# A two-block transformer kernel: second quad's layer norm, context remainders, last kernel's quantisation and row loads moved to other places

**Profile.** The page is one execution under the profiler, slowest core; times in us unless marked ns, Lnnn a source line. Parts: engine busy times, 40 slices in busy tenths (PEclk is TensorE's granted clock), DMA queues, the critical chain, the costliest instruction groups (busy, mean ns, idle before and its releaser), DMA issues.

```text
span 454.0 us, 6039 instructions
## 1 busy us (share of the span) xinstructions
PE 397.0 (87%) x2034; PEld 319.3 (70%) x2034; DVE 282.5 (62%) x510; ACT 191.4 (42%) x487; POOL 193.4 (43%) x173
## 2 busy tenths in 40 slices
PE   3869699699679999699998989999999999998731
PEld 1358588258558888688887878878888888886520
DVE  3645937843944455535546746768687777787664
ACT  1707222135311122135448746566666565653100
POOL 1677953705570000004934423334646554654322
PEclk9969899699989999999999999999999999999885
DMA  8997344104324479598995849383757576320201
GB/s 309 394 410 237 128 130 162 49 35 123 132 90 131 139 215 399 176 288 267 317 346 179 206 108 215 99 210 89 192 124 209 136 191 165 90 65 20 61 24 46
DMA packets 42541, 78.37 MB, mean 173 GB/s; under 512 B 4240, under 2 KB 28816, under 8 KB 40848
## 3 DMA queue, kind: packets, MB, share of 16 engines
q1 hardware_dynamic: 41824, 76.56, 55.3%
q10 hardware_dynamic: 688, 1.44, 1.0%
HBM read 45.48 MB, written 29.36 MB: 165 GB/s over the span
## 4 chain that ended last, share of the span: by engine, by line
PE 70%; DVE 12%; DMA 6%; ACT 5%; POOL 4%; issue 2%; SPq 1%; POOLq 0%; ACTq 0%; DVEq 0%
PE psum L85 13%; PE psum L87 13%; PE psum L86 13%; PE psum L1356 5%; PE psum L1385 4%; PE psum L1383 4%; PE psum L1384 4%; DMA q_t<-q_scratch 3%; PE psum L1240 2%; PE psum L1277 2%; PE psum L1275 2%; PE psum L1276 2%; DMA k_raw<-in_kernel_w 2%; PE psum L1226 2%; DMA cs<-in_ctx 1%
## 5 line engine op out<-in xcount | busy, mean ns | idle before, releaser
L498 POOL TENSOR_TENSOR probs<-probs,small_all 128x1024 f32<-128x1024 f32 x32 | 60.7, 1896 | 78.5 <-DVE small_all L984 78.5
L678 ACT ACTIVATE probs<-psum,small_all 128x256 f32<-128x256 f32 x128 | 59.3, 486 | 3.9 <-DVE small_all L977 3.9
L687 ACT CAST p_t<-psum 128x512 fp32r<-128x512 f32 x64 | 34.5, 591 | 38.6 <-PE psum L1356 38.6
L996 DVE TENSOR_TENSOR o_t<-psum,o_t 96x512 fp32r<-96x512 f32 x32 | 22.0, 686 | 44.4 <-ACT o_t L694 44.1
L85 PE MATMUL psum<-hid_hi,q_hi 128*128 128x512 f32 x96 | 39.1, 408 | 5.2 <-POOL q_lo L472 5.2
L908 DVE SCALAR_TENSOR_TENSOR stage<-psum,stage 128x512 fp32r<-128x512 f32 x24 | 16.5, 689 | 40.6 <-ACT stage L647 40.6
L1383 PE MATMUL psum<-o_w_hi,o_t 128*128 128x512 f32 x96 | 41.2, 429 | 0.0
L977 DVE TENSOR_REDUCE small_all<-psum 128x4 f32<-128x1024 f32 x32 | 38.9, 1214 | 3.6 <-PE psum L87 3.0
L989 DVE TENSOR_TENSOR p_t<-psum,p_t 128x512 fp32r<-128x512 f32 x64 | 40.9, 679 | 0.0
L647 ACT ACTIVATE stage<-psum 128x512 fp32r<-128x512 f32 x24 | 14.4, 601 | 60.6 <-PE psum L87 46.6
L85 PE MATMUL psum<-k_t,q_t 96*128 96x256 f32 x128 | 37.6, 294 | 1.2 <-DMA q_t<-q_scratch 1.2
(11 more groups left out here) (156 smaller groups left out, 992.5 us busy)
## 6 DMA issues: line engine op xcount, KB each, us to landing
q_t<-q_scratch SPq DMA_DIRECT2D x8, 1536.0 KB, 12.2
q_scratch<-stage SPq DMA_DIRECT2D x24, 384.0 KB, 4.0
v_scratch<-stage_v SPq DMA_DIRECT2D x16, 384.0 KB, 2.4
k_t<-k_scratch SPq DMA_DIRECT2D x8, 768.0 KB, 6.2
val<-v_scratch SPq DMA_DIRECT2D x8, 768.0 KB, 4.6
k_scratch<-stage SPq DMA_DIRECT2D x12, 384.0 KB, 3.0
q_raw<-in_w_q SPq DMA_DIRECT2D x6, 512.0 KB, 15.0
q_scratch<-stage SPq DMA_DIRECT2D x24, 128.0 KB, 5.2
```

The source lines that it names most:

```text
L498: nc.gpsimd.tensor_tensor(probs[j % 3][:], probs[j % 3][:], rinv[j % 2][:].unsqueeze(2).to_broadcast([P, G, 2 * P]), ALU.mult)\
L678: ins = nc.scalar.activation(probs[j % 3][:, h, :], scores(j)[:, h, :], ACT.Exp, bias=neg_max[j % 2][:, h:h + 1], accum_out=rsum[j % 2][:, ...
L687: nc.scalar.copy(p_t[j % 2][:, HI, c, :], bank(PT_BANK[c])).then_inc(pt_hi, 1)
```

**Starting point.**

| what | value |
|---|---|
| median of three runs | 460.18 us |
| the profiled execution's own time | 456.12 us |
| its span in the trace | 454.0 us |
| mean granted TensorE clock | 0.957 |
| busy: TensorE, VectorE, ScalarE, GpSimd | 397.0, 282.5, 191.4, 193.4 us |
| share of the chain that ended last: TensorE, VectorE, DMA, ScalarE, GpSimd | 70, 12, 6, 5, 4% |

**Task.**

```python
x = x + _L0_xattn_ref(_layernorm(x), ctx, ctx, Wt, Wp, Wg, Wz, gn_w, gn_b)  # per group: sum(p*g) * (Wz Wt ctx), group norm
x = x + _L0_ffn_ref(_layernorm(x), weight_q, fp8_scales, bias)              # x @ (weight_q * scales).T + bias
x = x + _L1_xattn_ref(_layernorm(x), ctx, Wq, Wk, Wv, Wo)                   # 16 heads of 96, 4 KV heads, ctx and x as keys
x = x + _L1_ffn_ref(_layernorm(x), kernel, bias)                            # fake_quant(xq @ kq + bq)
# _fake_quant(kernel, 8, axis=0): scale = max|kernel| of a column / 127; round(clip(kernel / scale)) * scale
```

**Patch.** Seven things change place or shape. The second quad's row statistics and layer norm (`x_statistics(2)`, `(3)`, `normalise(2)`, `(3)`) stand right behind the first group variance on VectorE, with their roots on GpSimd moved too. The remainders of the second quad's context move from GpSimd to the same place on VectorE, and their casts on ScalarE ahead of the first projection; `z_sb` moves to the place of `ln_t` for this. The query weights' casts and remainders come earlier but for the last. The last kernel (`k_raw`) is loaded to the place of the first dense weights as soon as these are free, its maxima are taken in two halves, and its quantisation stands between the second quad's projections, from the query projections on. The rows and contexts of the first stage are loaded batch by batch, the constants in two parts, the second quad's context quads ahead of the dense weights. The first key, query and value loads of the second stage wait for other things, and the later ones are issued one or two heads earlier. The arithmetic is the same. The diff, without the hunks that only follow from it:

```diff
...
@@ -145,14 +145,14 @@
                        for n, at, dt in (("hid_raw", 0, F32), ("hid_lo", 0, F32R), ("hid_hi", 8, F32R)))
-    z_sb = place("z_sb", 175, [P, QUAD, D])
+    z_sb = place("z_sb", 136, [P, QUAD, D])
     stage = [place(f"stage{i}", 183 + 4 * i, [P, QUAD, 2, P], F32R) for i in range(SLOTS)]
...
     kernel_scale, bias_q = place("kernel_scale", 203, [P, D]), place("bias_q", 205, [P, D])
-    k_raw, k_max, k_diag = (place("k_raw", 151, [P, KC, D]), place("k_max", 159, [P, D]),
-                    place("k_diag", 161, [P, 2, D]))
+    k_raw, k_max, k_diag = (place("k_raw", 120, [P, KC, D]), place("k_max", 128, [P, D]),
+                    place("k_diag", 130, [P, 2, D]))
...
@@ -239,9 +240,9 @@
     def _(sp):
-        def rows_in(dst, src, i, arrived):
-            sp.dma_start(dst[:, columns(pair(i)), :], src[columns(pair(i))].rearrange("b p d -> p b d"))\
-                .then_inc(arrived[i], 16)
+        def rows_in(dst, src, batches, arrived):
+            for b in batches:
+                sp.dma_start(dst[:, b, :], src[b]).then_inc(arrived[b], 16)
@@ -285,7 +286,8 @@
             else:
-                sp.wait_ge(ffn_mm, B)
+                sp.wait_ge(kernel_done, 1)
+                sp.wait_ge(spread, 2)
             sp.dma_start(q_t[b % 2][:].bitcast(F32), q_dram[b]).then_inc(qt_in[b % 2], 16)
@@ -303,7 +305,7 @@
             else:
-                sp.wait_ge(kernel_done, 1)
+                sp.wait_ge(proj_mm, Q_END[0])
             sp.dma_start(val[b % 2][:].bitcast(F32), v_dram[b]).then_inc(v_in[b % 2], 16)
@@ -332,22 +334,19 @@
-        rows_in(xs, x, 0, x_in)
-        rows_in(xs, x, 1, x_in)
+        rows_in(xs, x, quad(0), x_in)
         for u in range(KV_UNITS):
...
         context_in(0, 1)
-        rows_in(xs, x, 2, x_in)
-        rows_in(xs, x, 3, x_in)
-        rows_in(cs, ctx, 2, c_in)
-        rows_in(cs, ctx, 3, c_in)
+        rows_in(xs, x, quad(1), x_in)
+        context_in(1, 0)
+        context_in(1, 1)
         sp.dma_start(ffn_sb[:], ffn_w.rearrange("(k p) n -> p k n", p=P)).then_inc(ffn_in, 16)
...
         sp.dma_start(ffn_bias_sb[:], ffn_bias.partition_broadcast(P)).then_inc(fbias_in, 16)
-        context_in(1, 0)
-        context_in(1, 1)
+        rows_in(cs, ctx, quad(1), c_in)
         query_weights(0, Q_UNITS)
@@ -360,6 +359,8 @@
         spill(KV_END[0] + 6, KV_END[0] + 7)
+        sp.wait_ge(ffn_mm, B)
+        sp.dma_start(k_raw[:], kernel_w.rearrange("(k p) n -> p k n", p=P)).then_inc(kernel_in, 16)
         sp.wait_ge(x2_stored, 16 * B)
@@ -368,7 +369,6 @@
         spill(KV_END[0] + 10, Q_END[0])
-        sp.dma_start(k_raw[:], kernel_w.rearrange("(k p) n -> p k n", p=P)).then_inc(kernel_in, 16)
         spill(Q_END[0], Q_END[0] + 2)
@@ -379,9 +379,8 @@
         load_q(1)
-        spill(KV_END[1] + 4, KV_END[1] + 6)
         load_v(0)
-        spill(KV_END[1] + 6, N_PROJ)
+        spill(KV_END[1] + 4, N_PROJ)
         load_v(1)
@@ -389,13 +388,13 @@
                 j = b * KV + g
+                if g == 1 and b + 2 < B:
+                    load_k(b + 2)
+                    load_q(b + 2)
                 if j >= 1:
                     move(j - 1)
-                if g == 1 and 1 <= b and b + 1 < B:
+                if g == 0 and 1 <= b and b + 1 < B:
                     load_v(b + 1)
-                if g == 2 and b + 2 < B:
-                    load_k(b + 2)
-                    load_q(b + 2)
                 if g == 3 and b >= 3:
...
@@ -471,12 +470,6 @@
                     .then_inc(split[LO], 1)
-
-        def context_low(i, half):
-            pool.wait_ge(ctx_split[HI], 2 * i + half + 1)
-            at = slice(2 * half, 2 * half + 2)
-            nc.gpsimd.tensor_tensor(hid_lo[i][:, at], hid_raw[i][:, at], hid_hi[i][:, at].bitcast(F32),
-                                    ALU.subtract).then_inc(ctx_split[LO], 1)
@@ -530,25 +523,23 @@
         ln_root(2, ln0_mv, ln0_rstd)
+        ln_root(3, ln0_mv, ln0_rstd)
         dense_scaled()
         ln_root(0, ln1_mv, ln1_rstd)
-        context_low(1, 0)
         ln_root(1, ln1_mv, ln1_rstd)
-        context_low(1, 1)
         dense_low()
...
         ln_root(1, lat_mv, lat_rstd)
-        ln_root(3, ln0_mv, ln0_rstd)
-        low(q_split, q_raw, q_hi, q_lo, 1, 2)
         sums(4, B)
+        low(q_split, q_raw, q_hi, q_lo, 1, 4)
         group_moments(1)
         group_affine(1)
-        low(q_split, q_raw, q_hi, q_lo, 2, 4)
+        low(q_split, q_raw, q_hi, q_lo, 4, 5)
         ln_root(2, ln1_mv, ln1_rstd)
         ln_root(3, ln1_mv, ln1_rstd)
-        low(q_split, q_raw, q_hi, q_lo, 4, Q_UNITS)
+        low(q_split, q_raw, q_hi, q_lo, 5, Q_UNITS)
         biases(4, B)
@@ -582,8 +573,6 @@
         def context_high(i):
-            if i == 1:
-                act.wait_ge(y_out, QUAD)
             for half in range(2):
@@ -701,10 +690,12 @@
-        act.dma_start(consts_sb[:], consts).then_inc(const_in, 16)
-        for i in range(2):
-            act.dma_start(cs[:, columns(pair(i)), :], ctx[columns(pair(i))].rearrange("b p d -> p b d"))\
-                .then_inc(c_in[i], 16)
+        act.dma_start(consts_sb[:, 0:2 * P], consts[:, 0:2 * P]).then_inc(wz_in, 16)
+        for b in range(2):
+            act.dma_start(cs[:, b, :], ctx[b]).then_inc(c_in[b], 16)
+        act.dma_start(consts_sb[:, 2 * P:6 * P + 2], consts[:, 2 * P:6 * P + 2]).then_inc(const_in, 16)
+        for b in range(2, QUAD):
+            act.dma_start(cs[:, b, :], ctx[b]).then_inc(c_in[b], 16)
         act.wait_ge(wzt_mm, 1)
@@ -715,11 +706,11 @@
         nc.scalar.copy(ident16[:], ident)
+        context_high(1)
         projected(0, 1)
...
         dense_high()
-        context_high(1)
         projected(4, CTX_END[0])
@@ -728,24 +719,21 @@
         projected(CTX_END[0] + 2, CTX_END[0] + 3)
-        high(q_split, q_in, q_raw, q_hi, 1, 2)
+        high(q_split, q_in, q_raw, q_hi, 1, 3)
         projected(CTX_END[0] + 3, CTX_END[0] + 4)
...
         turned_high("l", 2, 4)
+        high(q_split, q_in, q_raw, q_hi, 3, 5)
         p_copy(4, 8)
...
         projected(CTX_END[1], CTX_END[1] + 1)
-        high(q_split, q_in, q_raw, q_hi, 2, 3)
+        high(q_split, q_in, q_raw, q_hi, 5, 6)
         projected(CTX_END[1] + 1, CTX_END[1] + 2)
-        high(q_split, q_in, q_raw, q_hi, 3, 4)
         y_normal(1)
-        for u in range(4, Q_UNITS):
-            projected(CTX_END[1] + u - 2, CTX_END[1] + u - 1)
-            high(q_split, q_in, q_raw, q_hi, u, u + 1)
-        projected(CTX_END[1] + 4, KV_END[0])
+        projected(CTX_END[1] + 2, KV_END[0])
         for b in range(4, B):
@@ -753,11 +741,10 @@
             turned_high("l", b, b + 1)
+        kernel_diagonals()
         projected(KV_END[0] + 11, Q_END[0])
-        projected(Q_END[0], Q_END[0] + 6)
-        kernel_diagonals()
-        projected(Q_END[0] + 6, KV_END[1] + 2)
         kernel_scale_copy()
+        projected(Q_END[0], KV_END[1] + 2)
         for u in range(O_UNITS):
...
@@ -910,11 +897,13 @@
-        def kernel_maxima():
-
-            ks.done(nc.vector.memset(k_ones[:], 1.0))
-            v.wait_ge(kernel_in, 16)
-            nc.vector.tensor_reduce(k_max[:], k_raw[:].rearrange("p k n -> p n k"), AX.X, ALU.max,
+        def kernel_maxima(half):
+
+            at = slice(half * D // 2, (half + 1) * D // 2)
+            if half == 0:
+                ks.done(nc.vector.memset(k_ones[:], 1.0))
+                v.wait_ge(kernel_in, 16)
+            nc.vector.tensor_reduce(k_max[:, at], k_raw[:, :, at].rearrange("p k n -> p n k"), AX.X, ALU.max,
                                     apply_absolute_value=True).then_inc(kmax_ready, 1)
@@ -1064,8 +1053,13 @@
         group_variance(0)
+        context_low(1, 0)
+        context_low(1, 1)
         x_statistics(2)
+        x_statistics(3)
         projected(1, 2)
+        normalise(2, ln0_rstd, ln0_done)
+        normalise(3, ln0_rstd, ln0_done)
         projected(2, 3)
@@ -1093,11 +1087,8 @@
         normalise(1, lat_rstd, lat_done)
-        x_statistics(3)
         projected(CTX_END[0] + 4, CTX_END[0] + 5)
         turned_low("l", 2, 4)
-        normalise(2, ln0_rstd, ln0_done)
-        normalise(3, ln0_rstd, ln0_done)
         weigh(4, 8)
@@ -1132,24 +1123,24 @@
         normalise(3, lat_rstd, lat_done)
+        bias_quantised()
+        kernel_maxima(0)
         for b in range(4, B):
...
             turned_low("l", b, b + 1)
+            if b == 5:
+                kernel_maxima(1)
+            if b == 6:
+                kernel_scales()
         projected(KV_END[0] + 11, Q_END[0])
-        bias_quantised()
+        kernel_scaled(0, 2)
         projected(Q_END[0], Q_END[0] + 1)
-        kernel_maxima()
-        projected(Q_END[0] + 1, Q_END[0] + 5)
-        kernel_scales()
-        projected(Q_END[0] + 5, KV_END[1] + 1)
-        kernel_scaled(0, 2)
-        projected(KV_END[1] + 1, KV_END[1] + 2)
         kernel_scaled(2, 4)
-        projected(KV_END[1] + 2, KV_END[1] + 3)
+        projected(Q_END[0] + 1, Q_END[0] + 2)
```

(31 more changed lines are left out.)

**Outcome.** The edit cost 0.83% of the run time.

The kernel after took 462.06 us, the median of 20 runs, and the kernel before 458.78 us in 20 runs of its own: a ratio of 1.0083, 95% interval 1.0053 to 1.0112. The change made the kernel slightly slower, where 446 us had been forecast. The profiled execution of after took 459.98 us, with a span of 458.1 us (before: 456.12 and 454.0).

The account below looks back on a forecast made before the run. Through the first stage and projections the kernel was taken as bound by TensorE's in-order products, each wait adding to the end. 6.5 + 3.3 + 3.5 + 0 + 1 = 14.3 off 460.18 gave about 446 us, range 438 to 455.

Parts of the forecast that it names:

- the norm: Second quad's first products: the 4.5 us wait for its layer norm and an estimated 2 us of slow clock go, 6.5.
- the query remainders: First query projection: half of GpSimd's last remainders, 2.3 us, goes, and about 1 us of clock and ScalarE's copies.
- the context remainders: First stage: the context remainder's 2.3 us wait goes, but VectorE's overrun of about 2 leaves no net gain.
- the slow clock behind it: Second quad's first pair of products and its followers, after the norm wait: an estimated 2 us goes.
- VectorE's overrun: Ahead of the first sums: second-quad work moved to VectorE fills its idle 4.8 us and overruns it by about 2.
- the last kernel: Longest wait for a projection's remainder: load and maxima come earlier, in halves, within the projection buffers' slack; 3.5 us go.
- Query loads issued earlier: Query loads: issued earlier, they may, together with constants landing first, bring 1 us more.
- Constants landing first: Constants' load: landing first, they may, together with query loads issued earlier, bring 1 us more.
- The strongest way to slower: Early context casts and the finished-kernel wait block ScalarE's and SyncE's queues, delaying projections and head loads: 466 us; slower 0.04.

**Why the prediction was wrong.**

**The main cause.** The change saved 9 to 10 us in the first stage and gave more than that back in three places, each a transfer that came to stand later, or no further ahead of its use, in a queue that works in order. In the trace of the kernel after, measured against the kernel before, TensorE loses 2.3 us up to the first projection, gains 9.1 up to the second quad's first turned batch, loses 6.7 between the fifth turned batch and the first softmax, and 5.6 from there to the first output product, which starts 5.4 us late. The forecast had been 14.3 us off, 446 us, with a range of 438 to 455. With the last kernel's rows loaded 25 us earlier, the key and query loads put back behind the moves and the first contexts loaded in pairs again, all else as in the change, the kernel took 447.25 us, 0.973 of the kernel before (0.967 to 0.980), where the change as made took 462.06. Alone, these three edits brought 4.9, 5.8 and 3.6 us.

**Right in the main, and in its sum partly by luck: the norm and the query remainders.** The forecast was 6.5 us from the second quad's norm moved ahead, 3.3 from the query remainders, and nothing net from the context remainders: 9.8. With the first contexts loaded as before, so that both kernels start their first projection alike (26.54 and 26.69 us), the first turned batch of the second quad starts at 122.07 us where it started at 132.36: 10.3 us (9.2 in the kernel with all three edits). The waits named did go: the norm's 4.5 us, the slow clock behind it (0.83 granted over the next 14.1 us, 1.00 over the 11.7 us for the same work with the change: 2.4 us, 2 forecast), and 3.9 us at the first query projection (2.4 of waiting and 1.5 of slower products, 3.3 forecast). But two misses offset each other. VectorE's overrun was mis-sized: the first turned rows started 4.6 us later than before (54.13 against 49.57), where an overrun of about 2 had been counted against a context wait of 2.3. And two waits of before for VectorE's remainders of projections, at 117 and 120 us, went too, 1.7 us that the forecast had not counted.

**Wrong: the last kernel.** The step was that its load and maxima, "a half at a time", fit "within the slack of the projection buffers", and that 3.5 us go. The work did fit; the load did not. Before, it was issued at 179.4 us, VectorE came to the maxima at 182.1 and stood 4.6 us. After, it was issued at 157.1 and VectorE came at 160.0: both had moved by some 22 us, and the 8.3 us of landing kept VectorE standing for 5.3 us, in front of the remainders that TensorE needed. Nor was it issued "as soon as" the place of the first dense weights was free, as the change has it: their last product ended at 149.4 us, and the load stood in SyncE's list behind stores of projections that were still being made, the last of them issued at 156.2. An issue at 149.4 and the same landing would have had it there at 157.7, ahead of VectorE (an estimate; not run). TensorE waited 4.6 us for these remainders, and its granted clock between 157 and 180 us was 0.85 where it was 1.00 before: its products ran at 0.43 us instead of 0.23 for a while after the wait, the pace of the lower of its two levels (1.2 GHz) and of the higher (2.4). With the same work on rows loaded 25 us earlier, both were gone and the way from the fifth turned batch to the first softmax was 6.2 us shorter. A wait for a load had been moved along with its load, and the forecast counted it as gone.

Nor would the 3.5 us have come with the load in time: that way took 73.1 us with the early load and 72.6 before. The projections then waited for other things: with all three edits, 1.1 us for the kernel's diagonals and 2.2 us for staging buffers whose stores took 12 to 15 us to land.

**Wrong in sign: the query loads.** "Query loads issued earlier" were to bring part of 1 us. They did take away the 1.2 us that TensorE had waited for queries, but the forecast did not count what the loads went ahead of. Keys and queries are 2.25 MB, and the move of the first head's results, 32 KB a piece, stood behind them in the same queue: it was issued 2.3 us after the query load and landed after 13.6 us, with that load (15.6 us) at about 258 us. The median move of this kernel takes 2.0 us. TensorE waited 5.4 us for it, and its first products after ran at the lower clock. With only the key and query loads put back behind the moves, the stretch from the first softmax to the first output product took 16.2 us again instead of 21.8, and the kernel 456.23 us. TensorE waited for such a move once in the run, at the first batch.

The Trainium skill, "DMA: Bandwidth & Descriptors", section "Queues, rings and completion order", says that each DMA engine takes a ring's descriptors in the order of the ring. The move that landed 13.6 us after its issue, when the load ahead of it was done, agrees with it.

**Wrong in sign: the start.** "Constants landing first" was counted as part of that 1 us. The first of the four first contexts did come earlier, but the two last ones were issued up to 1.4 us later, while the other queue was loading rows and weights: the wait for contexts ended at 13.2 us instead of 7.9, and the first projection started 2.3 us later. TensorE's list needs all four contexts, so the last one counts. With constants and contexts loaded as before and all else as in the change, the first projection started at 26.54 us again, and the kernel took 458.42 us. Whether the cutting or the order cost more was not tested. The Trainium skill, "DMA: Bandwidth & Descriptors", section "Issuing engines are not separate DMA queues", says that transfers issued by different engines run on the same 16 DMA engines and interleave. The trace agrees: ScalarE's queue held nothing but these contexts and the constants, 1.4 MB, and yet a context of 256 KB took 7.1 us in the median, while SyncE's queue moved 5.5 MB in the first 20 us.

**The strongest way to slower** had been named as early casts and the wait for the finished kernel ahead of the first key load, with 466 us, and slower had been given a chance of 0.04. That the time came near it is luck; the reason was another one. SyncE did wait 2.9 us for the finished kernel ahead of the first key load, but TensorE was busy without a gap from 180 to 230 us all the same, and for 54.9 of the 56.5 us from 180 on. The first projection of after waited for its own quad's context remainder (3.1 us, as before), not for the second quad's casts.

**What to carry to other kernels.**

A load that is moved earlier is worth nothing if its use moves as far: compare the time of issue plus landing with the time at which the consumer gets there, since in an in-order queue the consumer's wait holds up all that stands behind it. Before a large transfer is issued earlier, list the small ones that will then queue behind it, and who waits for those. And where the consumer needs all pieces of a load, look at when the last one lands: here, cut up and reordered, the first piece came earlier and the last later, and the last counted.

**What the runs showed of the hardware.**

A 32 KB transfer within SBUF took 13.6 us to land behind 2.25 MB of loads from HBM on the same queue, and 1.9 us at the shortest among the moves from 240 to 270 us of the same kernel.

The same norm on VectorE (128x512, float32) took 0.49 us a batch in a stretch where GpSimd was nearly idle (0.99 us for two, at 153 us), and 1.03 a batch at 44 us (4.11 for four), where GpSimd was busy for 7.1 of the 10 us around. At the faster pace the four would have taken 2.2 us less, about half of the 4.6 us by which the first turned rows came late. That GpSimd is the reason was not tested.
